# Operands of 24 rows instead of 96 in the first attention layer of a two-layer transformer

### What does this kernel compute?

```python
def _L0_attn_ref(x, q_heads, k_heads, v_heads, output_proj):
    D_MODEL, NUM_HEADS = 128, 16
    DK = D_MODEL // NUM_HEADS          # 8
    B, S, _ = x.shape                  # 4, 1024
    def proj(W):
        return (x @ W.T).reshape(B, S, NUM_HEADS, DK).transpose(0, 2, 1, 3)
    q, k, v = (proj(q_heads), proj(k_heads), proj(v_heads))
    scores = jnp.einsum('bhqd,bhkd->bhqk', q, k) * (1.0 / jnp.sqrt(DK))
    causal = jnp.triu(jnp.ones((S, S), bool), k=1)
    scores = jnp.where(causal, -jnp.inf, scores)
    attn = jax.nn.softmax(scores, axis=-1)
    out = jnp.einsum('bhqk,bhkd->bhqd', attn, v)
    return out.transpose(0, 2, 1, 3).reshape(B, S, D_MODEL) @ output_proj.T

x = x + _L0_attn_ref(_layernorm(x), ...)
x = x + _L0_ffn_ref(_layernorm(x), ...)
x = x + _L1_attn_ref(_layernorm(x), ...)   # 16 heads; operands of 96 rows
x = x + _L1_ffn_ref(_layernorm(x), ...)
```

### Which lines change?

The row of the maximum moves from partition 96 to partition 3·R: 24 in the first attention layer, 96 as before in the second. With it the products contract over 24 (S) and 25 (T) rows in the first layer. The zero fills of kT, kS, qT and qS (two tiles of each) go. The fill of ones in kT covers partitions 0 to 31 in the first layer, of which 0 to 23 are overwritten by the loads that follow, and partition 96 alone in the second.

```diff
-    MROW = 96
-
     def __init__(self, nc, c, name, HG, R, shared_k):
         self.nc, self.R, self.KH = nc, R, 1 if shared_k else HG
+
+        self.MROW = 3 * R
         tiles = lambda n, heads: [c.enter_context(nc.sbuf_tensor(f"{name}{n}{i}", [P, heads, SEQ], F32R)) for i in range(2)]
         self.qS, self.kS, self.qT, self.kT = tiles("qS", HG), tiles("kS", self.KH), tiles("qT", HG), tiles("kT", self.KH)
 
     def prepare(self, pool, done):
 
-        zeroed = (*self.kT, *self.kS, *self.qT, *self.qS) if 3 * self.R < self.MROW else ()
-        for t in zeroed:
-            self.nc.gpsimd.memset(t[:, :, :].bitcast(F32), 0.0).then_inc(done, 1)
-        if zeroed:
-
-            pool.wait_ge(done, len(zeroed))
+        first = self.MROW // 32 * 32
+        last = max(self.MROW + 1, first + 32) if first < self.MROW else self.MROW + 1
         for t in self.kT:
-            self.nc.gpsimd.memset(t[self.MROW:self.MROW + 1, :, :].bitcast(F32), 1.0).then_inc(done, 1)
+            self.nc.gpsimd.memset(t[first:last, :, :].bitcast(F32), 1.0).then_inc(done, 1)
```

### What does the profiler show before the change?

How to read it: one execution, slowest core, us unless ns; L and a number is a source line. 1 busy time by engine, 2 the same in 40 slices (tenths; PEclk the granted TensorE clock), 3 DMA queues, 4 the chain that set the end, 5 groups by cost and what they waited for, 6 DMA issues and landing times. The chain is left out here.

```text
span 2474.8 us, 46755 instructions
## 1 busy us (share of the span) xinstructions
PE 2254.1 (91%) x12010; PEld 1400.4 (57%) x12012; DVE 1610.4 (65%) x6226; ACT 1485.9 (60%) x2705; POOL 472.6 (19%) x814
## 2 busy tenths in 40 slices
PE   3499999999966999999886999999999985999998
PEld 2355555555554777777633555555555474666665
DVE  4487776778545666666655666666666526777776
ACT  0246665666746888888742555555555564666665
POOL 4111111111111000000000111111111103444444
PEclk9779998989977999999997999999999995999999
DMA  3623332323110000000076555555555300000000
GB/s 81 187 41 52 58 57 38 48 57 52 21 77 1 1 1 1 1 0 0 0 269 148 123 123 123 123 122 125 122 123 122 72 30 26 5 5 5 8 4 8
DMA packets 69675, 152.25 MB, mean 62 GB/s; under 512 B 12833, under 2 KB 29745, under 8 KB 69041
## 3 DMA queue, kind: packets, MB, share of 16 engines
q1 hardware_dynamic: 69552, 150.93, 26.7%
HBM read 119.14 MB, written 31.21 MB: 61 GB/s over the span
## 5 line engine op out<-in xcount | busy, mean ns | idle before, releaser
L623 ACT ACTIVATE a1p<-a1T 128x512 f32<-128x512 f32 x576 | 331.4, 597 | 295.6 <-PE a1T L723 295.0
L569 DVE CUSTOM_DVE_ANT_0 a1ms<-a1S,mask_q 128x128 bf16<-128x128 f32 (+1 forms) x758 | 387.8, 553 | 184.7 <-issue 181.1
L569 DVE CUSTOM_DVE_ANT_0 a0ms<-a0S,mask_q 128x384 bf16<-128x384 f32 (+2 forms) x752 | 386.3, 553 | 116.4 <-issue 112.7
L623 ACT ACTIVATE a0p<-a0T 128x512 f32<-128x512 f32 x576 | 331.2, 595 | 198.9 <-PE a0T L723 194.9
L702 PE MATMUL a1O<-a1p,a1v 128*33 128x512 f32 (+3 forms) x1536 | 304.6, 496 | 0.9 <-POOL a1p L537 0.8
L1182 DVE TENSOR_TENSOR m_hl<-m_h,m_hh 128x512 fp32r<-128x512 f32 x288 | 198.0, 690 | 159.3 <-ACT m_hh L1129 159.0
L723 PE MATMUL a0T<-a0qT,a0kT 97*128 97x512 f32 (+3 forms) x768 | 269.1, 402 | 0.4 <-ACT a0p L623 0.4
L723 PE MATMUL a1T<-a1qT,a1kT 97*128 97x512 f32 (+3 forms) x768 | 263.8, 391 | 1.7 <-DMA a1qT<-a1mr 1.7
L662 PE MATMUL a0S<-a0kS,a0qS 96*128 96x384 f32 (+2 forms) x752 | 233.8, 371 | 30.9 <-DMA a0kS<-scr_k 26.0
L723 PEld LDWEIGHTS a1T<-a1qT,a1kT 97*128 97x128 f32 x768 | 131.8, 189 | 201.9 <-ACT a1p L623 144.5
L1535 DVE TENSOR_TENSOR m_hl<-m_h,m_hh 128x512 fp32r<-128x512 f32 x136 | 178.5, 1312 | 89.6 <-ACT m_hh L1480 88.6
(11 more groups left out here) (255 smaller groups left out, 3926.2 us busy)
## 6 DMA issues: line engine op xcount, KB each, us to landing
a1qS<-scr_q SPq DMA_DIRECT2D x96, 256.0 KB, 6.3
a1qT<-scr_q SPq DMA_DIRECT2D x96, 256.0 KB, 4.1
a1kS<-scr_k SPq DMA_DIRECT2D x96, 128.0 KB, 7.1
a1kT<-scr_k SPq DMA_DIRECT2D x96, 128.0 KB, 4.9
scr_q<-p_hi SPq DMA_DIRECT2D x32, 256.0 KB, 2.3
scr_q<-p_lo SPq DMA_DIRECT2D x32, 256.0 KB, 2.5
a0qS<-scr_q SPq DMA_DIRECT2D x48, 128.0 KB
a0kS<-scr_k SPq DMA_DIRECT2D x48, 128.0 KB
```

The lines of the kernel that those rows point to most:

```text
L569: nc.vector.tensor_tensor_reduce(masked_s[spare][:, 0:c1 - c0], buf[:, 0:c1 - c0], k.mask_q[:, SEQ - w + c0:SEQ - w + c1], 1.0, NEVER, ALU ...
L623: nc.scalar.activation(prob[p % PBUF][:, h, :], t_ps[slot % 2][:, :], ACT.Exp, scale=scale)\
```

### How fast was the old version?

| | before |
|---|---|
| median of 3 runs | 2479.57 us |
| profiled execution | 2476.56 us, span 2474.8 us |
| PE / DVE / ACT / POOL busy | 91% / 65% / 60% / 19% |
| mean granted TensorE clock | 0.942 |
| first projection and its loads | about 34 to 113 us |
| first attention | about 113 to 690 us |

### What happened to the run time?

Slower: a run takes 14.0% more time than it did.

| | before | after |
|---|---|---|
| median of 10 runs | 2484.73 us (2473.43 to 2508.22) | 2836.94 us (2823.66 to 2847.58) |
| ratio of after to before | | 1.140, 95% interval 1.136 to 1.144 |
| span of the profiled execution | 2474.8 us | 2827.8 us |
| mean granted TensorE clock | 0.942 | 0.802 |

The account below looks back on a forecast made before the run. It took VectorE's round, with transposes behind it, as the path in the projection while fills run, and TensorE as the limit in the first attention. The sum was 2479.6 - 13 = 2467 us, range 2455 to 2740.

Parts of the forecast that it names:

- 13 us gained in the projection: First projection: without eight zero fills, slow supertiles of 10.4 us become about 4.8; 15 us at most, 13 taken.
- no change in the attention: First attention layer: TensorE is the limit and streamed columns stay the same; loads, softmax and row of maxima keep their sizes.
- a product's time goes by its columns: TensorE in attention: a product's time goes by the columns that stream, which stay the same, so no time changes.
- the sum: Whole kernel: 2479.6 - 13 = 2467 us, the only gain lying ahead of the barrier before attention.
- The rival: Attention: 24- and 25-row products could hold 1.2 GHz; a quarter of 530 us at half speed adds about 130; slower: 0.42.
- The row it rested on: Profile from 128 to 135 us: TensorE 92% busy with 96-row score products, granted 0.50; 1.00 only after 128-row value products began.

### Why was the prediction wrong?

The prediction had two parts: 13 us gained in the projection, and no change in the attention, because a product's time goes by its columns. It gave 2467 us as the likeliest time and 2740 us as the upper bound; the kernel took 2836.94 us against 2484.73 (ratio 1.140).

**The main cause.** With 24 and 25 rows in its products TensorE was granted 1.2 GHz nearly all through the first attention: a mean clock of 0.51 instead of 0.93, and 942 us instead of 577 for the same 4300 or so products. With the zero fills back and the maximum's row left at partition 24, contracting over 96 and 97 rows took 2516.9 us (1.0035 of the kernel before, interval 0.9997 to 1.0073), over 24 and 25 rows 2851 us (one run); the clock from 300 to 500 us was 0.90 and 0.50. Nothing but the row range of two instructions differs between those two kernels.

**The gain in the projection was right.** Ten GpSimd fills became two, they end at 42.9 us instead of 71.3, VectorE's normalisation runs at 1.11 us instead of 5.1 to 5.3 from then on, and the first score product starts 11.4 us earlier (13 forecast). With the fills put back it started 13 to 20 us later than in the changed kernel, so one pair of traces gives the size only roughly. It is about thirty times smaller than the loss.

**"A product's time goes by its columns" was right, but only at a given clock.** A round of the same products (eight that multiply by the values, then two T and three S, the transposed and the plain score products) took 1.63 us with 97 rows and 1.62 us with 25 rows at the full clock, 2.88 and 2.87 us at the low one. The step that failed is the next one: the sum took the granted clock for fixed, though it is a result of what TensorE does, and the change alters just that. TensorE was busy in 97% of the stage before, so the stage had almost no slack to take up a loss of clock.

**The rival named the mechanism and was priced too low.** The prediction's way to a slower kernel was that products of so few rows hold the clock down; it let a quarter of 530 us of attention run at half speed, 130 us. Nearly all of the stage did, and that is 365 us. It isn't four times 130, since a round takes 1.77 times as long at the low clock and not twice, and since the stage before had low stretches of its own (0.93). The row it rested on was the one that should have moved the sum: TensorE 92% busy with 96-row products and still at 0.50 for 7 us. One detail of the reading was wrong. It said that the clock came back only after the 128-row value products had begun. In the kernel before it stood at 1.00 in the half microsecond from 149.5 us, after a dense run of S and T products, and the first value product of 128 rows started at 150.2 (a product that clears its accumulator at 149.8). So products of 96 and 97 rows that follow each other closely were enough, but for one short transpose of the maxima over 128 rows at 148.4.

**What raises and drops it.** With 97 rows for the first two of 16 groups, 25 in the loop and 97 in the last two, the clock was 1.00, fell about 6 us after the first 25-row product with TensorE busy all the time, stayed at 0.50, and returned in the last two groups, 14 us after the first product of 97 rows: 2769 us. So it isn't a start that went wrong, and idle time isn't needed. The Trainium skill, "TensorE: Matmul & The Clock Gate", section "What's actually happening", has the gate set by how busy TensorE has been recently. If busy is read as the page of the profile counts it, this case disagrees: 200 of 200 us busy at 0.50 with 24 and 25 rows, 193 of 200 us busy at 0.91 with 96 and 97. The measurement decides: the rows that a product addresses count too, even where they hold zeros.

**Between the two numbers.** With 65 rows in both products the kernel took 2628 us and the clock went back and forth (0.65 to 0.91 over 100 us). It first rose 156 us after the start of the stage, against 36 us in the kernel before. Once fallen, it stayed low for 7 to 20 us with 96 and 97 rows (after three waits in the kernel before) and for 6 to 100 us with 65. How rows, columns and gaps are weighed together stays open. In three places (the kernel after at 613 us, the one with 65 rows at 400, the one with 97 rows at the end of the stage at 928) the clock rose while or just after eight transposes over all 128 rows ran. That fits, but was not tested alone, and such transposes don't always do it: in the kernel after they run once in each of the 16 groups, and the clock rose after five of them (at 265, 439, 613, 787 and 961 us) and not, for two, after those at 204 and 319 us.

**A second, smaller effect.** Products of different height next to each other can lose the hiding of their weight loads. 64 rows in S and 65 in T took 2951 us, 65 in both 2628: with 64 and 65 at the low clock a T product of 512 columns was followed after 0.73 us instead of the 0.43 us seen with 24 and 25, the 0.29 us of the load now being paid. 96 in S and 25 in T did the same (0.72 us, 3037 us in all). 24 with 25 and 96 with 97 did not. The Trainium skill, "TensorEngine Tiling (Array Packing)", section "Key Properties", states that changing the tiling mode drains TensorE. The traces agree in so far as the two pairs of heights that lose the hiding are on different sides of that page's mode sizes of 32 and 64 rows, and the pairs that keep it are on one side; the mode itself is in no row here. The changed kernel also goes back and forth between 24 or 25 rows and value products over 128, and its round at the low clock took 2.87 us, against 2.88 with 97 rows, so that change of height shows no price (there the loads start with their products in both). Whether the clock in those two kernels was low for the rows or also for the gaps that the loads leave was not parted. In the changed kernel itself this effect plays no part: S and T share the hiding there.

### What carries over to other kernels?

Where TensorE is the limit, the granted clock is part of the cost of a product, and a short contraction is not free of it: before cutting rows that "do nothing", look for a stretch of busy TensorE at 0.50 in the profile, and price the case that the whole stage stays there. Here zero rows up to 96 were worth 334 us, and the fills that they need cost 11 to 20. Where rows have to go or be added, keep the heights of products that alternate alike, and read in the PEld rows whether loads still start ahead of their products.

### What did the runs show of the hardware?

- The granted clock depends on the number of rows addressed by products, zero or not: 0.90 with 96 and 97 rows, 0.66 with 65 (to and fro), 0.50 with 24 and 25, all from 300 to 500 us. Where weight loads were also unhidden it was 0.52 (64 and 65) and 0.50 (96 and 25).
- At one clock rows cost nothing: a round took 1.62 us with 25 and 1.63 us with 97 at the high clock, 2.87 and 2.88 us at the low one.
- One more zero row (64 to 65 in S, beside 65 in T) took 323 us off: weight loads of 0.29 us were hidden again and the mean clock was 0.66 instead of 0.52. How much each is worth was not parted.
- A GpSimd fill of 32 partitions by 4096 takes 3.6 us, as one of 128 partitions or of one does. While fills ran in the kernel before, VectorE's normalisation of four tiles took 5.1 to 5.3 us instead of 1.1.
